# A relational graph layer on one core: POOL waits for the landing of every fourth gather

## What was changed

Before it issues gather `t`, for each `t` from 20 on that is a multiple of 4, POOL also waits until gather `t - 1` has landed, on the semaphore of that gather's slot. The gathers, their order, their buffers and all other engines' programs are the same. The first 17 gathers are issued with no such wait.

```diff
@@ -56,6 +56,7 @@
 RAW = 2 * TPB
 GROUPS = -(-TPB // 2)
 HIGH_AHEAD = 4
+BATCH = 4
 LOW_AHEAD = 3
 LAST = BLOCKS - 1
 FREE_W = 25
@@ -378,6 +379,9 @@
                     pool.wait_ge(gathered[k], i * 16)
                 if t >= RAW:
                     pool.wait_ge(low_done, group_of(t - RAW) + 1)
+                if t >= TPB and t % BATCH == 0:
+                    before, slot = divmod(t - 1, TPB)
+                    pool.wait_ge(gathered[slot], (before + 1) * 16)
                 pool.indirect_dma_start(
                     raw[:, t % RAW], None, x, bass.IndirectOffsetOnAxis(ap=src[:, t:t + 1], axis=0)).then_inc(gathered[k], 16)
```

## The program it belongs to

```
seg = edge_dst * 40 + edge_type
S = segment_sum(h[edge_src], seg, n * 40).reshape(n, 40, 128)
cnt = segment_sum(ones, seg, n * 40).reshape(n, 40)
agg = einsum('nrd,rdf->nf', S, relation_weights) + cnt @ rFeatures
h = agg * deg ** -0.5
h = relu(h + h @ loop_weight)
out = layernorm(x + h)
```

## Where the time went without the edit

| what | value |
|---|---|
| median of 3 runs | 1139.43 us (1136.39 to 1140.29) |
| the profiled execution's own time | 1140.13 us |
| span of that execution | 1138.3 us |
| granted clock of PE, mean | 0.994 of full speed |
| PE busy | 949.4 us (83%) |
| DVE busy | 886.4 us (78%) |
| POOL busy | 848.6 us (75%) |
| ACT busy | 643.0 us (56%) |
| bytes moved by DMA | 65.25 MB, mean 57 GB/s |

### One profiled run, no edit

How to read it: one execution, slowest core, us unless ns; L and a number is a source line. 1 busy time by engine, 2 the same in 40 slices (tenths; PEclk the granted TensorE clock), 3 DMA queues, 4 the chain that set the end, 5 groups by cost and what they waited for, 6 DMA issues and landing times.

```text
span 1138.3 us, 32681 instructions
## 1 busy us (share of the span) xinstructions
PE 949.4 (83%) x6713; PEld 842.1 (74%) x6713; DVE 886.4 (78%) x3020; ACT 643.0 (56%) x1472; POOL 848.6 (75%) x846
## 2 busy tenths in 40 slices
PE   3788888888888888888888888888888888888887
PEld 1477777777777777787777777777877777777777
DVE  6777787788778878787787788788877877787783
ACT  2656655565556555555655565555555655655561
POOL 7777777777777777777777777777777777777750
PEclk9899999999999999999999999999999999999999
DMA  5312122212212222121212112222221221222210
GB/s 149 85 52 56 54 58 56 55 53 57 56 53 58 56 55 55 56 58 53 56 55 55 55 53 58 58 55 56 56 57 54 58 55 55 54 55 55 55 47 15
DMA packets 46935, 65.25 MB, mean 57 GB/s; under 512 B 15434, under 2 KB 33222, under 8 KB 46902
## 3 DMA queue, kind: packets, MB, share of 16 engines
q0 software_dynamic: 26592, 54.51, 17.5%
q10 hardware_dynamic: 14032, 6.35, 1.9%
q1 hardware_dynamic: 6278, 4.05, 1.3%
HBM read 61.65 MB, written 3.20 MB: 57 GB/s over the span
## 4 chain that ended last, share of the span: by engine, by line
POOL 45%; issue 19%; DMA 13%; PE 7%; ACT 5%; DVE 5%; ACTq 3%; DVEq 1%; POOLq 1%; SPq 0%
POOL raw L381 45%; DMA raw<-x,src 13%; ACT ring L453 5%; PE agg_ps L782 3%; PE win_ps L774 3%; DVE rows L586 2%; ACTq L287 1%; DVE ring L687 1%; POOLq L380 1%; DVEq L586 1%; PE win_ps L769 0%; DVEq L687 0%; ACT rows L431 0%; DMA w<-type_rest 0%; ACTq L431 0%
## 5 line engine op out<-in xcount | busy, mean ns | idle before, releaser
L381 POOL DMA_INDIRECT raw<-x,src x831 | 846.8, 1019 | 253.4 <-issue 227.7
L782 PEld LDWEIGHTS agg_ps<-ring,w 128*128 128x128 f32 x4018 | 557.4, 191 | 106.7 <-issue 67.6
L782 PE MATMUL agg_ps<-ring,w 128*128 (+1 forms) x4018 | 574.1, 275 | 50.4 <-ACT agg_sb L468 46.4
L774 PE MATMUL win_ps<-hot,rows 128*128 128x480 f32 x1662 | 558.2, 423 | 1.2 <-DVE rows L586 1.2
L453 ACT COPY ring<-win_ps 128x451 f32 x831 | 464.1, 559 | 112.7 <-ACT ring L453 42.4
L590 DVE TENSOR_SCALAR hot<-iota,key_f 128x480 fp32r<-128x480 f16 x831 | 395.5, 476 | 0.0
L431 ACT CAST rows<-raw 128x256 fp32r (+3 forms) x440 | 173.0, 394 | 354.6 <-DMA raw<-x,src 339.9
L687 DVE TENSOR_TENSOR ring<-ring,win_ps 128x41 f32 x831 | 188.0, 226 | 191.1 <-ACT ring L453 170.9
L774 PEld LDWEIGHTS win_ps<-hot,rows 128*128 128x128 f32 x1662 | 257.9, 192 | 6.0 <-DVE rows L586 1.3
L586 DVE TENSOR_TENSOR rows<-raw,rows 128x256 fp32r<-128x256 f32 (+1 forms) x440 | 178.6, 407 | 23.9 <-issue 20.8
L769 PE MATMUL win_ps<-hot_node,hot_type 128*128 128x12 bf16 x831 | 87.3, 172 | 115.6 <-DVE ring L687 109.6
(11 more groups left out here) (70 smaller groups left out, 175.3 us busy)
## 6 DMA issues: line engine op xcount, KB each, us to landing
raw<-x,src POOLq DMA_INDIRECT x831, 2.5
out<-out_sb ACTq DMA_DIRECT2D x48, 64.0 KB
x_blk<-x ACTq DMA_DIRECT2D x47, 64.0 KB
w<-relation_w SPq DMA_DIRECT2D x8, 320.0 KB
w<-dst_main SPq DMA_DIRECT2D x1, 415.0 KB
w<-type_main SPq DMA_DIRECT2D x1, 415.0 KB
src<-src_main SPq DMA_DIRECT2D x1, 406.5 KB
loop<-loop_w SPq DMA_DIRECT2D x1, 64.0 KB, 4.3
```

Source lines behind the costliest of these rows:

```text
L381: pool.indirect_dma_start(raw[:, t % RAW], None, x, bass.IndirectOffsetOnAxis(ap=src[:, t:t + 1], axis=0)).then_inc(gathered[k], 16)
L774: ins = nc.tensor.matmul(banks[bank_of(k)][:, 0:R * WIN], rows[:, k, part, :], hot[:, hot_of(k)], start=False, stop=(part == PARTS - 1), s ...
L782: ins = nc.tensor.matmul(agg_ps[:], w[:, r, :], ring[:, r, bass.ds(seg, BLOCK)], start=(r == 0), stop=(r == COLS - 1))
```

## Timing with the edit

The edit cost 34.4% of the run time.

The changed kernel takes 1530.61 us (median of 8 runs, 1527.98 to 1531.87) against 1139.34 us before on the same chip (8 runs): a ratio of 1.344, 95% interval [1.342, 1.346]. It is slower, as forecast, but by 391 us and not by 296 us, and the time lies above the range of 1402 to 1468 us.

The account below looks back on a forecast made before the run. POOL's gathers were taken to bound the kernel; each of 203 waits adds 2.78 - 1.32 = 1.46 us, 296 us in all, with almost nothing given back. Predicted: 1139 + 296 = 1435 us, range 1402 to 1468 us.

Parts of the forecast that it names:

- The main cause: POOL paces nearly the whole kernel; 203 new waits on its path cost 1.46 us each, 296 us in all.
- The landing: On POOL at each new wait: a gather lands 2.50 us after its start.
- The restart: On POOL, from a landing to the next gather's start: 0.2 to 0.4 us, taken as 0.28 us.
- The engines behind POOL: Engines other than POOL, busy 83% at most, fall to about 66%; their work still fits between gathers.
- The way to a time that is not slower: On POOL, waits hide four gathers' preparation (244 us) and 66 us of disturbances vanish: 1125 us; chance of faster 0.01.

## Review

### Why the prediction was wrong in its size

**The main cause, and it was the right one.** POOL issues 831 gathers back to back and sets the end; before the change one started every 1.32 us. Each of the 203 new waits makes POOL stand still (a stop) until a gather has landed. The last gather starts 390.8 us later, and the kernel takes 391 us more. With the wait for the gather three before, landed by then, the same 203 waits cost 10 us (1150.34 us); with the wait for the one two before they cost 140 us (1280.19 us); with half as many waits for the last gather the kernel lost 187 us (1327.56 us). What costs is the exposed way from a gather's start to POOL's next one. Some 10 us of the 391 us are longer pauses at seven gathers, told in the last section; the waits as such add nothing that the traces show.

**The landing: right.** The prediction took 2.50 us from the start of a gather to its landing, out of the chain of waits. After the change it took 2.46 us for the gather that started at 506.74 us and was waited for, and the median of all landings stayed at 2.5 us. The page "DMA: Bandwidth & Descriptors" of the Trainium skill (section "Anatomy of one DMA — SWDGE (gpsimd) path") gives a fixed cost of about 2.0 us for such a DMA plus its bytes at 436 GB/s; for 64 KB an estimate by it is 2.15 us, and the trace's 2.5 us, which count from POOL's start, decide.

**The restart: the step that failed.** The prediction put 0.28 us between landing and POOL's next gather, between the 0.18 us that ACT needed after a landing and the 0.30 us gap that always stands ahead of a gather. It is 0.78 us (landing at 506.74 + 2.46 = 509.20 us, next gather at 509.98 us). The 0.30 us gap was only the part of an indirect DMA's preparation that sticks out between two gathers; the rest, with a piece of 0.52 us in POOL's queue, ran hidden under the gather before. A stop takes that cover away. With a memset put between wait and gather, POOL worked 0.14 us after the landing and the gather still started 0.82 us after it, so it is the preparation of the indirect DMA that needs the time, not POOL's waking. What that preparation consists of, the traces don't show. ACT's 0.18 us was a row of another engine and another kind of instruction. The 0.50 us too few, 203 times, are 101 us.

The same page of the Trainium skill, in the same section, puts the sequencer's dispatch of such a DMA at about 50 ns; no row here shows that dispatch by itself. The whole way from landing to POOL's start is 0.78 us in this trace, so that figure alone is no price for a restart.

**The rest of the sum.** From start to start a stop took 3.34 us in the mean of 203, against 2.78 us predicted: 0.50 us of restart, and 0.06 us since some stops run longer than the usual one. In all 203 x 0.557 = 113 us more. The other 627 steps took 1.296 us in the mean and not 1.324 us, so 627 x 0.028 = 18 us were given back, where the prediction expected almost none. 113 - 18 = 95 us: this is what lies between 1435 and 1530 us.

**The engines behind POOL: right that they fit, wrong in how busy they are.** The prediction said that their work still fits and that the busiest, TensorE, falls from 83% to about 66%. It fell to 72%: its granted clock fell from 0.994 to 0.874, its mean matmul of the window products rose from 423 to 474 ns, and its busy time from 949.4 to 1100.9 us.

```profile
L774 PE MATMUL win_ps<-hot,rows 128*128 128x480 f32 x1662 | 558.2, 423 | 1.2 <-DVE rows L586 1.2
L778 PE MATMUL win_ps<-hot,rows 128*128 128x480 f32 x1662 | 634.7, 474 | 1.2 <-DVE rows L590 1.2
```

(The first line is from before the change, the second from after it.) That looks like a second cause. It is none: with only the first and the last of a block's 41 weight matmuls left in the looped steps, and the same gathers, the clock fell further to 0.600, and the kernel took 1532.62 us all the same.

**The way to a time that is not slower: it didn't come.** The prediction named as strongest counter case that the wait would hide the preparation of all four gathers of a batch. The gaps inside a batch stayed at 0.30 us: what the wait exposes is added once, and nothing is taken off the three gathers behind it.

**Open.** Why a gather is shorter after the change (974 against 1019 ns in the mean, with 940 ns the shortest before) wasn't tested. It isn't TensorE: with few matmuls it was 976 ns.

### What to carry to other kernels

Ask of every wait whether what it waits for is already there. Here a gather took 2.5 us to land while a new one started each 1.25 to 1.32 us, so a wait for the gather three before was nearly free, one for the gather two before cost 0.69 us (140 us for 203), and one for the last cost 1.93 us. And a gap between back-to-back instructions of a saturated engine is not what the engine needs after a stop: behind it may lie preparation that is covered by the instruction before (0.30 us seen, 0.78 us after a stop). Take the price of a restart from a place where that engine and that kind of instruction really stood waiting, or give the range the width of not knowing it.

### What the runs showed of the hardware

- An indirect DMA that POOL issues is busy there for 0.94 us where nothing disturbs it, and lands some 2.5 us after its start (2.46 us at one stop). The Trainium skill says as much in "Perfetto Trace Analysis" (section "DMA Instruction — SWDGE (GPSIMD)"): the instruction's end in the profile is the end of writing descriptors, not of moving data. The trace agrees as far as it can: the landing comes 1.52 us after that end.
- From a landing, POOL starts a one-column memset after 0.14 us, and an indirect DMA after 0.78 us.
- A wait that is already satisfied costs POOL nothing that the trace shows: with the wait for the gather three before, 198 of the 203 gathers behind a wait start after the usual gap of 0.30 us.
- At some gathers, all of them 97 or a multiple of 97 apart, something holds POOL's queue up. At gather 404 of the changed kernel, a stop, the piece between the wait and the next event of the queue took 2.89 us in place of 0.52 us (lines below), and the idle time ahead of the gather was 4.71 us and not 2.3 us; at gather 792, also a stop, it was 4.72 us. With few weight matmuls the same two show 4.69 and 4.70 us. Behind a stop the hold-up sticks out less: a gap of 1.97 and 1.95 us at the first gather behind one (113 and 501), 1.11 and 1.25 us at the second (210 and 598), 0.54 and 0.30 us at the third (307 and 695). With a stop only ahead of every eighth gather, 404, 501 and 598 are the fourth to sixth behind a stop, and show the usual 0.30 us. Before the change no gap shows it. This fits one hold-up of some 2.4 us (an estimate, 4.71 - 2.3) that stays hidden when POOL's queue is several gathers ahead of its work, a lead that each stop takes away. The same gathers are hit with 203 memsets more in POOL's program and, as long as they stand close behind a stop (113, 210, 307 and 792), with half the waits, so it goes by the count of gathers and not by that of instructions. The gaps of the seven gathers that show it, less the usual ones, are some 10 us of the loss. What it is, the records don't say.

```profile
721.36 2.50 DMA raw<-x,src
723.87 0.02 issue
723.89 0.04 POOLq L384
723.93 2.89 issue
726.82 0.02 POOLq L381
726.84 0.18 issue
```
